# GpSimd takes low parts, weighted sums and normed rows of a gated attention and expert block; statistics of the second half three slots later

## The chip, the cores and the metric

One core of a Trainium2 chip runs the kernel. The metric is the device time in microseconds. Every time below comes from the runs of the kernel before, or from its one profiled execution. TensorE does matrix products, VectorE and ScalarE work on rows of 128 partitions, GpSimd (POOL in the profile) issues the indirect transfers and can do simple arithmetic on SBUF but not on PSUM, and SyncE (SP) issues the other transfers.

## The reference, cut to what matters

1024 tokens (4 x 256) of width 256. A softmax of normalised similarities is weighted and added to x; then a router picks 2 of 8 experts for each token, and shared experts of width 1024 see all tokens.

```python
kv  = k_v @ W_k.T + b_k
out = einsum('bij,bjd->bid', layernorm(x), kv)
sim = einsum('bid,bjd->bij', out, kv) * scale
sim = (sim - mean(sim)) * rsqrt(var(sim) + 1e-6) * gamma + beta
x   = x + tanh(g_xattn) * softmax(sim)
h   = layernorm(x)
logits = h @ router_w ;  top 2, scores = softmax(top 2)
combined = sum over the 2 of  score * (silu(h @ w1g) * (h @ w1u)) @ w2
shared = silu(h @ w_gate) * (h @ w_up) @ w_down
x   = x + tanh(g_ffn) * (combined + shared)
```

## The kernel before

**Tiles and halves.** The tokens are 8 tiles of 128 rows (NT), in two halves of 4 (HT). `x_sb` holds x and, later, x plus attention; `mid` (also `z_sb`) holds the softmax's numbers; `xT_sb` holds x transposed and later, as `h_sb`, the normed rows.

**Split numbers.** A product of float32 precision is made of three float16 ones. A matrix is split into a high part (`wsh`, `hTh`), rounded after a scale, and a low part (`wsl`, `hTl`), what the rounding lost. ScalarE writes the high parts (`shared_high`, L918; `hT_high`, L970), VectorE the low ones (`shared_low`, L591; `hT_low`, L631). The shared weights come raw into `raws`, in the memory of `w1l`: gate (m = 0) and up (m = 1), 1024 columns each, in 2 chunks of the contraction. Low parts are made in four groups g of 256 columns, 2 x 256 elements in a partition for each m; a high part covers half the columns.

**Slots.** TensorE works through 24 slots. For each half of the tokens there are 8 up slots (c = 0 to 7; 128 columns of gate and up, 12 matmuls of 128x512, L1235 to L1237) and then 4 down slots (L1251). Slots 0 to 7 are the first half's up slots. After an up slot ScalarE does the silu of the gate (L1025) and VectorE the product (`shared_product`, L651), which frees the two banks. Three bank pairs are there, but `turn` gives slots 3, 5 and 7 the pair of slot 0 and slots 4 and 6 that of slot 1: the matmuls of slot 6 wait for product 4 (`used`, `sact_ready`), those of slot 5 for product 3. Slots 2, 4 and 6 wait also for the low parts of their group (`lows_ready`). After slot 3 comes the router of the first half (L1138), after slot 6 the transposes of the second half (`trans_h(1)`, L1149), each of which waits for its tile of normed rows (`h_ready`).

**The start.** For the first half: statistics of the similarities, the root `rsqrt` (11 small instructions, each waiting for the one before), the softmax (`scored` L548, `largest` L552, exponentials L955), `weights` (1 / sum), the weighted sum `attended` (L569, one multiply-add on a tile), statistics (L574, L578), another root, offset (L583), normed rows (`normed`, L637), transposes, parts, slot 0. The second half's softmax runs beside the first slots. `steps_before` and `steps_after` are tables by slot that say what else VectorE and ScalarE do ahead of and behind that slot's own work: on VectorE `second_stats` after slot 0, `second_factor` (the root and offset) after slot 2, `normed(1)` after slot 3. `warm_up` matmuls on zeros keep TensorE busy while it would wait.

**Order.** Each engine runs its own program in order; everything else is semaphores. A wait that isn't met holds up all that stands behind it on its engine. After the slots, GpSimd gathers blocks of 128 tokens by expert (L401), and 23 blocks go through their expert (L1180, L1198, L1201); the gathers need the count of tokens by expert and all of `h_rows`, to which SyncE writes the low and high rows (`h_low`, L771) of both halves.

## Time and profile before

| | us |
|---|---|
| median of 3 runs | 223.57 |
| lowest, highest | 223.05, 226.22 |
| the profiled execution | 222.81 |
| its span | 221.0 |

The time of an execution is 1.8 us more than the span of its instructions. The profile is of one execution, taken by the hardware. PE is TensorE's matmuls, PEld its weight loads. A row's start counts from the span's start. The rows that matter stand in their own section below. An interval in brackets behind a row is idle time ahead of it, with what ended it.

### The profile page before, as it was taken

How to read it: one execution, taken by the hardware profiler on the slowest of the kernel's cores; microseconds unless marked ns; L12 is line 12 of the kernel's file. 1: busy time of each engine (PE TensorE's matmuls, PEld its weight loads, DVE VectorE, ACT ScalarE, POOL GpSimd, SP SyncE). 2: the span in 40 equal slices, each digit the busy share in tenths (PEclk: the TensorE clock that was granted, in tenths of full speed). 3: DMA queues.
4: the chain of work that ended last, by engine and by line, in shares of the span. 5: the costliest groups of instructions: out<-in, count | busy, mean ns of one | idle time of the engine just before them, and what ended most of it. 6: DMA issues, size and time to landing. Idle time of an engine off the chain costs nothing.

```text
span 221.0 us, 4145 instructions
## 1 busy us (share of the span) xinstructions
PE 204.7 (93%) x1156; PEld 127.4 (58%) x1156; DVE 158.1 (72%) x471; ACT 129.7 (59%) x216; POOL 66.6 (30%) x69
## 2 busy tenths in 40 slices
PE   7998579999999989999999999999999999999960
PEld 2564233364798634557776676556656766665640
DVE  2679899997589899699338778878786764444440
ACT  2237929637896084629197888788875344344420
POOL 6000000000000000056102366737086858535432
PEclk9999699999999999999999999999999999999998
DMA  6999900000221620249825888979748586554233
GB/s 175 309 429 423 373 7 0 0 1 3 95 96 28 259 95 0 46 191 217 264 93 154 262 164 247 183 156 266 100 80 119 92 129 89 90 98 49 24 33 43
DMA packets 21896, 30.32 MB, mean 137 GB/s; under 512 B 13778, under 2 KB 17234, under 8 KB 20466
## 3 DMA queue, kind: packets, MB, share of 16 engines
q1 hardware_dynamic: 17312, 23.75, 34.3%
q0 software_dynamic: 4416, 6.03, 19.6%
q10 hardware_dynamic: 146, 0.27, 0.5%
q8 instruction: 11, 0.18, 0.3%
q14 instruction: 11, 0.09, 0.2%
HBM read 21.39 MB, written 5.64 MB: 122 GB/s over the span
## 4 chain that ended last, share of the span: by engine, by line
PE 69%; DVE 23%; ACT 2%; issue 2%; POOLq 1%; DVEq 0%
PE bank L1180 26%; PE bank L1198 8%; PE bank L1251 7%; PE bank L1201 4%; PE bank L1188 4%; PE bank L1235 4%; PE bank L1237 4%; PE bank L1236 4%; PE bank L1069 3%; DVE wsl L591 2%; DVE w1l L492 2%; DVE early L651 2%; PE bank L1138 2%; DVE mid L548 1%; DVE w2l L497 1%
## 5 line engine op out<-in xcount | busy, mean ns | idle before, releaser
L401 POOL DMA_INDIRECT mid<-h_rows,rows x23 | 25.7, 1116 | 111.1 <-DVE rows L766 91.2
L1180 PE MATMUL bank<-w1h,mid 128*128 x184 | 59.0, 379 | 0.0
L426 POOL DMA_INDIRECT out_rows<-early,rows x23 | 37.2, 1617 | 38.4 <-DMA out_rows<-early,rows 29.4
L1180 PE MATMUL bank<-w1l,mid 128*128 x92 | 34.9, 379 | 0.0
L815 DVE SCALAR_TENSOR_TENSOR xT_sb<-bank,act_e,sg 128x512 f32<-128x512 f32 x23 | 17.3, 750 | 20.7 <-PE bank L1180 20.7
L1251 PE MATMUL bank<-wd_sb,early 128*128 128x256 f32 x128 | 29.0, 382 | 0.4 <-DVE early L651 0.4
L1180 PEld LDWEIGHTS bank<-w1h,mid 128*128 128x128 f16 x184 | 18.4, 100 | 18.5
L1251 PEld LDWEIGHTS bank<-wd_sb,early 128*128 128x128 f32 x128 | 24.0, 190 | 4.6 <-DVE early L651 1.3
L997 ACT ACTIVATE sg<-bank,silu_e 128x512 f32<-128x512 f32 x23 | 15.8, 687 | 18.0 <-PE bank L1180 18.0
L1235 PE MATMUL bank<-hTh,wsh 128*128 128x512 f16 x64 | 24.3, 379 | 1.9 <-DVE x_sb L833 0.8
L1237 PE MATMUL bank<-hTh,wsl 128*128 128x512 f16 x64 | 24.2, 379 | 0.0
L1236 PE MATMUL bank<-hTl,wsh 128*128 128x512 f16 x64 | 24.2, 379 | 0.0
L1040 ACT ACTIVATE early<-bank,y_f 128x256 f32<-128x256 f32 x23 | 10.8, 468 | 20.4 <-PE bank L1201 19.2
L1198 PE MATMUL bank<-w2h,early 128*128 x88 | 20.5, 273 | 0.2 <-DVE early L845 0.2
L1198 PE MATMUL bank<-w2l,early 128*128 x88 | 20.5, 273 | 0.0
L492 DVE SCALAR_TENSOR_TENSOR w1l<-stage,wscale,w1h 128x1024 f16<-128x1024 f32 x16 | 20.3, 1276 | 0.0
L901 ACT ACTIVATE w1h<-stage,wscale 128x1024 f16<-128x1024 f32 x16 | 17.4, 1138 | 2.1 <-DVE wscale L472 2.1
L845 DVE SCALAR_TENSOR_TENSOR early<-early,bank 128x512 f16<-128x512 f16 x22 | 15.1, 685 | 3.7 <-ACT early L1032 3.4
L891 ACT ACTIVATE w1h<-stage 128x1024 f16<-128x1024 f32 x16 | 16.7, 1045 | 0.0
L855 DVE SCALAR_TENSOR_TENSOR early<-bank,y_f,early 128x256 f32<-128x256 f32 x23 | 11.0, 479 | 7.1 <-ACT early L1040 7.1
L1069 PE MATMUL bank<-warm 128*128 128x512 bf16 x43 | 14.0, 492 | 1.3 <-DVE warm L512 1.3
L1032 ACT ACTIVATE early<-bank 128x512 f16<-128x512 f32 x22 | 13.1, 597 | 3.0 <-issue 2.0
(212 smaller groups left out, 323.3 us busy)
## 6 DMA issues: line engine op xcount, KB each, us to landing
stage<-in_w SPq DMA_DIRECT2D x8, 1024.0 KB, 5.2
stage<-in_w SPq DMA_DIRECT2D x8, 512.0 KB, 5.6
xT_sb<-in_xT SPq DMA_DIRECT2D x2, 512.0 KB, 6.9
x_sb<-in_x SPq DMA_DIRECT2D x2, 512.0 KB, 8.2
w1l<-in_wg SPq DMA_DIRECT2D x1, 1024.0 KB, 10.8
w1l<-in_wu SPq DMA_DIRECT2D x1, 1024.0 KB, 12.6
wd_sb<-in_wd SPq DMA_DIRECT2D x1, 1024.0 KB, 19.4
h_rows<-w2l SPq DMA_DIRECT2D x2, 512.0 KB, 2.6
```

The costliest lines, as they stand in the source:

```text
L401: pool.indirect_dma_start(out=xg[b % NX], out_offset=None, in_=h_dram, in_offset=bass.IndirectOffsetOnAxis(ap=rows[:, b:b + 1], axis=0)).t ...
L426: pool.indirect_dma_start(out=out, out_offset=bass.IndirectOffsetOnAxis(ap=rows[:, b:b + 1], axis=0), in_=ysb[b % 3], in_offset=None, comp ...
L492: dve.scalar_tensor_tensor(w1l[:, e, k, :], stage[:, e % 2, k * F2:(k + 1) * F2], wscale[:, e, 0:1], w1h[:, e, k, :], ALU.mult, ALU.subtra ...
L815: dve.scalar_tensor_tensor(act[:, :], bank[2][:, :], act_e[:, bass.ds(e, 1)], sg, ALU.mult, ALU.mult).then_inc(act_ready, 1)
L901: se.activation(w1h[:, e, k, :], stage[:, e % 2, k * F2:(k + 1) * F2], ACT.Copy, scale=wscale[:, e, 0:1]).then_inc(high1_ready, 1)
L1069: pe.matmul(bank[b][:, :], warm[:, 0:P], warm[:, :], start=True, stop=True)
L1180: last = pe.matmul(bank[(0, 2)[side]][:, :], x_[s][:, k * P:(k + 1) * P], w_[:, bass.ds(e, 1), k, side * F:(side + 1) * F].rearrange("p a ...
L1198: pe.matmul(y[:, 0:D], aTh[:, c * P:(c + 1) * P], w_[:, bass.ds(e, 1), c, :].rearrange("p a d -> p (a d)"), start=(c == 0 and w_ is w2h), ...
L1235: pe.matmul(b[:, :], wh_, hTh[:, k, cols], start=(k == 0), stop=False)
L1236: pe.matmul(b[:, :], wh_, hTl[:, k, cols], start=False, stop=False)
L1237: last = pe.matmul(b[:, :], wl_, hTh[:, k, cols], start=False, stop=(k == KC - 1))
L1251: last = pe.matmul(bank[Y_BANK[n_down % 3]][:, 0:D], saT[:, m, c * P:(c + 1) * P], wd_sb[:, m, :], start=(m == 0), stop=(m == SC - 1))
```

## The change

**What it does.**
- GpSimd makes the low parts of groups 1 to 3, for gate and up: a scale of the raw weights in place, a wait, a subtraction (12 instructions). VectorE keeps group 0.
- GpSimd makes the second half's weighted sums: a product and a sum for each of 4 tiles; VectorE only computes the factor `einv` and signals it (`einv_ready`).
- GpSimd makes the second half's normed rows (4) and both halves' low rows for `h_rows` (`h_low_here`, 2 instructions each).
- VectorE takes the second half's statistics after slot 3 and not after slot 0, the root after slot 4 and not after slot 2.
- ScalarE makes two of the first half's four normed tiles (`ACT_TILES`). Its order at the start is another: the first square of the raw weights ahead of the second half's keys, the second behind the squares of similarities; three high parts ahead of the normed tiles, and the fourth (up, second half of the columns) after slot 1.
- VectorE does the first softmax with the first maximum one step earlier and the weights in two pairs. The second shared exponent and scale are done between the small steps of the root.
- TensorE does the first half's similarities ahead of the second half's values. It has 12 and 6 warming matmuls where it had 10, 12 and 8. Slot 0 has its matmuls in another order (`first_up`): those on `hTh` first, those on `hTl` last. Slots 2, 4 and 6 wait for GpSimd (`lows_here_ready`).

**The order on GpSimd, ahead of the first gather.** The second half's work stands behind all the low parts (`w1l` is here the raw weights, `mid` the softmax's numbers). This is the changed kernel:

```order
30 L416 TENSOR_SCALAR w1l<-w1l,wscale_s 128x2x256 [waits highs_ready0]
31 L419 TENSOR_TENSOR wsl<-w1l,wsh 128x2x256 [waits scaleds_here]
32 L416 TENSOR_SCALAR w1l<-w1l,wscale_s 128x2x256 [waits highs_ready1]
33 L419 TENSOR_TENSOR wsl<-w1l,wsh 128x2x256 [waits scaleds_here]
38 L434 TENSOR_SCALAR mid<-mid,einv 128x256 [waits einv_ready]
39 L434 TENSOR_SCALAR mid<-mid,einv 128x256
40 L437 TENSOR_TENSOR x_sb<-mid,x_sb 128x256 [waits weighted]
45 L439 TENSOR_TENSOR x_sb<-mid,x_sb 128x256 [waits weighted]
46 L443 TENSOR_SCALAR xT_sb<-x_sb,rh,offh 128x256 [waits x1_ready,rh_ready]
47 L443 TENSOR_SCALAR xT_sb<-x_sb,rh,offh 128x256 [waits x1_ready] x3
```

None of these was on GpSimd before. Row 32 is group 2's up part, which needs the fourth high part of ScalarE.

**VectorE from the second softmax's end.** Before, it did the low parts, the sums and product 0, and the statistics came next:

```order
96 L591 SCALAR_TENSOR_TENSOR wsl<-w1l,wscale_s,wsh 128x2x256 [waits highs_ready] x2
97 L565 RECIPROCAL einv<-esum 128x4 [waits exp_ready]
98 L566 TENSOR_SCALAR einv<-einv,tanhs 128x4 [waits dve_step]
99 L569 SCALAR_TENSOR_TENSOR x_sb<-mid,einv,x_sb 128x256 [waits dve_step]
100 L569 SCALAR_TENSOR_TENSOR x_sb<-mid,einv,x_sb 128x256 x3
101 L651 SCALAR_TENSOR_TENSOR early<-bank,up_f,sg 128x512 [waits ssilu_ready]
102 L574 BN_STATS stats<-x_sb 128x6 [waits x1_ready] x4
```

In the changed kernel the same place reads:

```order
99 L691 RECIPROCAL einv<-esum 128x4 [waits exp_ready]
100 L692 TENSOR_SCALAR einv<-einv,tanhs 128x4 [waits dve_step]
101 L696 SCALAR_TENSOR_TENSOR early<-bank,up_f,sg 128x512 [waits ssilu_ready]
102 L696 SCALAR_TENSOR_TENSOR early<-bank,up_f,params 128x512 [waits ssilu_ready]
103 L696 SCALAR_TENSOR_TENSOR early<-bank,up_f,xT_sb 128x512 [waits ssilu_ready]
104 L696 SCALAR_TENSOR_TENSOR early<-bank,up_f,sg 128x512 [waits ssilu_ready]
105 L626 BN_STATS stats<-x_sb 128x6 [waits x1_ready] x4
109 L696 SCALAR_TENSOR_TENSOR early<-bank,up_f,params 128x512 [waits ssilu_ready,dve_step]
110 L495 TENSOR_SCALAR r_y<-var 128x4
```

The statistics stand behind products 0 to 3 and ahead of product 4, and `x1_ready` is now GpSimd's signal.

The diff, cut:

```diff
@@ -402,6 +406,43 @@
+            count = [0]
+            def shared_low_here(g, m):
+                cols = slice(g * GW, (g + 1) * GW)
+                raw = raws[:, m * NS:(m + 1) * NS].rearrange("p (k f) -> p k f", k=KC)[:, :, cols]
+                pool.wait_ge(highs_ready[m], g // 2 + 1)
+                pool.tensor_scalar(raw, raw, wscale_s[:, m:m + 1], None, ALU.mult).then_inc(scaleds_here, 1)
+                count[0] += 1
+                pool.wait_ge(scaleds_here, count[0])
+                pool.tensor_tensor(wsl[:, m, :, cols], raw, wsh[:, m, :, cols], ALU.subtract).then_inc(lows_here_ready, 1)
+            def h_low_here(hf):
+                tiles = slice(hf * HT, (hf + 1) * HT)
+                pool.wait_ge(h_high_ready, hf + 1)
+                pool.wait_ge(hT_done, KC * (hf + 1))
+                pool.tensor_scalar(h_sb[:, tiles, :], h_sb[:, tiles, :], H_SCALE, None, ALU.mult).then_inc(h_scaled, 1)
+                pool.wait_ge(h_scaled, hf + 1)
+                pool.tensor_tensor(h_parts[:, tiles, 1, :], h_sb[:, tiles, :], h_parts[:, tiles, 0, :], ALU.subtract).then_inc(h_low_ready, 1)
+            for g in range(1, GROUPS):
+                for m in range(2):
+                    shared_low_here(g, m)
+            pool.wait_ge(einv_ready, 1)
+            for t in range(HT, NT):
+                pool.tensor_scalar(z_sb[:, t, :], z_sb[:, t, :], einv[:, t:t + 1], None, ALU.mult).then_inc(weighted, 1)
+                if t > HT:
+                    pool.wait_ge(weighted, t - HT)
+                    pool.tensor_tensor(x_sb[:, t - 1, :], z_sb[:, t - 1, :], x_sb[:, t - 1, :], ALU.add).then_inc(x1_ready, 1)
+            pool.wait_ge(weighted, HT)
+            pool.tensor_tensor(x_sb[:, NT - 1, :], z_sb[:, NT - 1, :], x_sb[:, NT - 1, :], ALU.add).then_inc(x1_ready, 1)
+            pool.wait_ge(rh_ready, 2)
+            for t in range(HT, NT):
+                pool.wait_ge(x1_ready, t + 1)
+                pool.tensor_scalar(h_sb[:, t, :], x_sb[:, t, :], rh[:, t:t + 1], offh[:, t:t + 1], ALU.mult, ALU.add).then_inc(h_ready, 1)
+            for hf in range(2):
+                h_low_here(hf)
...
@@ -601,29 +651,25 @@
             dve.wait_ge(x_in[1], 16)
-            between = [x_stats(t) for t in range(HT, NT)]
-            rsqrt(rs[:, 0:HT], var[:, 0:HT], 0, HT, between, negative=True)
-            assert not between
-            softmax_in(0, HT)
+            rsqrt(rs[:, 0:HT], var[:, 0:HT], 0, HT, [x_stats(t) for t in range(HT, NT)], negative=True)
+            softmax_first()
             x_variance(HT, NT)
-            shared_exponent(0)()
-            settle()
+            weights(0, 2, [shared_exponent(0)])
             shared_scale(0)()
-            weights(0, HT)
-            for t in range(HT):
-                attended(t)()
-            shared_exponent(1)()
+            attended(0)()
+            attended(1)()
+            weights(2, HT)
+            attended(2)()
+            attended(3)()
             for t in range(HT):
                 stats_of(t)
-            settle()
-            shared_scale(1)()
             settle()
...
             link(dve.scalar_tensor_tensor(var[:, HT:NT], ssim[:, HT:NT], 1.0 / TB, cvar[:, HT:NT], ALU.mult, ALU.add))
-            rsqrt(rh[:, :], var[:, :], 0, NT)
+            idle = lambda: None
+            rsqrt(rh[:, :], var[:, :], 0, NT, [idle] * 3 + [shared_exponent(1), idle, shared_scale(1)])
             norm_offset(0, HT)
-            link(dve.tensor_scalar(rs[:, HT:NT], rh[:, HT:NT], -1.0, None, ALU.mult))
...
@@ -633,18 +679,17 @@
                 dve.wait_ge(rh_ready, hf + 1)
-                for t in range(hf * HT, (hf + 1) * HT):
+                for t in range(hf * HT, hf * HT + (HT if hf else HT - ACT_TILES)):
                     dve.tensor_scalar(h_sb[:, t, :], x_sb[:, t, :], rh[:, t:t + 1], offh[:, t:t + 1], ALU.mult, ALU.add).then_inc(h_ready, 1)
...
             hT_low(0)
-            shared_low(1)
+            link(dve.tensor_scalar(rs[:, HT:NT], rh[:, HT:NT], -1.0, None, ALU.mult))
             softmax_in(HT, NT)
-            shared_low(2)
-            weights(HT, NT)
-            for t in range(HT, NT):
-                attended(t)()
+            dve.wait_ge(exp_ready, NT)
+            link(dve.reciprocal(einv[:, HT:NT], esum[:, HT:NT]))
+            dve.tensor_scalar(einv[:, HT:NT], einv[:, HT:NT], tanhs[:, 0:1], None, ALU.mult).then_inc(einv_ready, 1)
...
@@ -782,7 +821,6 @@
             steps_before = {
-                8: [lambda: h_low(1)],
                 9: [lambda: low1_of(0, 0)],
...
@@ -791,11 +829,8 @@
             steps_after = {
-                0: [second_stats],
-                2: [second_factor],
-                3: [lambda: normed(1)],
-                4: [lambda: shared_low(3)],
-                5: [lambda: h_low(0)],
+                3: [second_stats],
+                4: [second_factor],
                 6: [lambda: hT_low(1)],
...
@@ -943,11 +978,11 @@
             values(1)
+            shared_square(0)
             keys(1)
...
             se.activation(tanhs[:, :], gates, ACT.Tanh).then_inc(tanh_ready, 1)
-            shared_square(0)
...
@@ -956,13 +991,18 @@
             exponentials(0, HT)
-            shared_square(1)
             for t in range(HT, NT):
...
                 se.activation(z_sb[:, t, :], sim_of(t), ACT.Square, accum_out=ssim[:, t:t + 1]).then_inc(ssim_ready, 1)
-            for m in range(2):
-                shared_high(m, 0)
+            shared_square(1)
+            shared_high(0, 0)
+            shared_high(0, 1)
+            shared_high(1, 0)
+            se.wait_ge(rh_ready, 1)
+            se.wait_ge(x1_ready, HT)
+            for t in range(HT - ACT_TILES, HT):
+                se.activation(h_sb[:, t, :], x_sb[:, t, :], ACT.Identity, scale=rh[:, t:t + 1], bias=offh[:, t:t + 1]).then_inc(h_too_ready, 1)
...
@@ -1207,13 +1250,30 @@
             norm_shared(0)
-            warm_up(10, 7)
+            warm_up(12, 7)
             pe.wait_ge(scales_ready, 1)
             pe.wait_ge(exp_ready, HT)
-            warm_up(12, 7)
+            warm_up(6, 7)
             trans_h(0)
-            warm_up(8, 7)
+            def first_up():
+                gate, up = bank[G_BANK[0]][:, :], bank[U_BANK[0]][:, :]
+                for m, b in ((0, gate), (1, up)):
+                    for k in range(KC):
+                        pe.wait_ge(hTh_ready, k + 1)
+                        pe.wait_ge(highs_ready[m], 1)
+                        pe.matmul(b, wsh[:, m, k, 0:P], hTh[:, k, 0:512], start=(k == 0), stop=False)
+                    pe.wait_ge(lows_ready, m + 1)
+                    for k in range(KC):
+                        pe.matmul(b, wsl[:, m, k, 0:P], hTh[:, k, 0:512], start=False, stop=False)
+                for k in range(KC):
+                    pe.wait_ge(hTl_ready, k + 1)
+                    for m, b in ((0, gate), (1, up)):
+                        last = pe.matmul(b, wsh[:, m, k, 0:P], hTl[:, k, 0:512], start=False, stop=(k == KC - 1))
+                last.then_inc(sup_done, 1)
...
@@ -1222,20 +1282,23 @@
                         pe.wait_ge(hT_ready, KC)
-                    if hf == 0 and c % 2 == 0:
-                        pe.wait_ge(lows_ready, 2 * (c // 2 + 1))
+                    if hf == 0 and c in (2, 4, 6):
+                        pe.wait_ge(lows_here_ready, c)
                     if hf and c in (1, 2):
                         pe.wait_ge(sum_ready, HT)
-                    if n_up in (0, SC):
+                    if n_up == SC:
                         pe.wait_ge(hTl_ready, KC * (hf + 1))
                     cols = slice(hf * 512, (hf + 1) * 512)
-                    for m, b in ((0, bank[G_BANK[turn(hf, c)]]), (1, bank[U_BANK[turn(hf, c)]])):
+                    if n_up == 0:
+                        first_up()
+                    for m, b in () if n_up == 0 else ((0, bank[G_BANK[turn(hf, c)]]), (1, bank[U_BANK[turn(hf, c)]])):
                         for k in range(KC):
...
                             last = pe.matmul(b[:, :], wl_, hTh[:, k, cols], start=False, stop=(k == KC - 1))
-                    last.then_inc(sup_done, 1)
+                    if n_up:
+                        last.then_inc(sup_done, 1)
                     n_up += 1
```

## Rows read from the trace of the kernel before

**Rows 1.** Page, part 1: busy us (share of the span), instructions.

```profile
PE 204.7 (93%) x1156; PEld 127.4 (58%) x1156; DVE 158.1 (72%) x471; ACT 129.7 (59%) x216; POOL 66.6 (30%) x69
```

**Rows 2.** Chain of waits, ahead of slot 0: start us, us, what.

```profile
30.16 1.38 DVE xT_sb L637 x4
31.54 1.32 DVE wsl L591 x2
32.86 1.20 DVE hTl L631 x2
```

**Rows 3.** TensorE's timeline: start us, us, engine, line, op [idle before].

```profile
24.63 0.56 PE L1123 MATMUL bank<-sumsq_s,ones 128*128 128x1 f32 x2 [2.67 <-ACT wsh L911]
...
30.63 1.41 PE L1149 MATMUL bank<-ident,xT_sb 128*128 128x128 f32 x8 [1.52 <-DVE xT_sb L637]
...
34.21 0.38 PE L1235 MATMUL bank<-hTh,wsh 128*128 128x512 f16 x1 [0.45 <-DVE hTl L631]
...
36.79 0.38 PE L1235 MATMUL bank<-hTh,wsh 128*128 128x512 f16 x1
...
46.73 0.38 PE L1235 MATMUL bank<-hTh,wsh 128*128 128x512 f16 x1
...
52.46 0.38 PE L1235 MATMUL bank<-hTh,wsh 128*128 128x512 f16 x1 [0.39 <-DVE wsl L591]
...
55.05 1.04 PE L1149 MATMUL bank<-ident,xT_sb 128*128 128x128 f32 x8
...
56.06 0.38 PE L1235 MATMUL bank<-hTh,wsh 128*128 128x512 f16 x1
```

**Rows 4.** Waits of TensorE: engine line waited for: us, times, longest.

```profile
PE bank L1235 <- DVE x_sb L833: 0.8, 1, 0.8
```

**Rows 5.** VectorE's timeline, 25 to 54 us.

```profile
25.23 0.16 DVE L503 TENSOR_SCALAR nexp_s<-bank 128x1 int32<-128x1 int32 x1 [0.42 <-PE bank L1123]
...
35.30 0.87 DVE L548 SCALAR_TENSOR_TENSOR mid<-bank,rs,params 128x256 f32<-128x256 f32 x2
...
40.04 1.67 DVE L569 SCALAR_TENSOR_TENSOR x_sb<-mid,einv,x_sb 128x256 f32<-128x256 f32 x4
...
43.72 0.38 DVE L578 BATCH_NORM_AGGREGATE mvh<-stats 128x2 f32<-128x6 f32 x4
...
45.66 0.16 DVE L454 TENSOR_SCALAR r_y<-var 128x4 int32<-128x4 int32 x1
...
47.84 0.16 DVE L583 SCALAR_TENSOR_TENSOR offh<-rh,mvh 128x4 f32<-128x4 f32 x1
...
50.91 1.40 DVE L591 SCALAR_TENSOR_TENSOR wsl<-w1l,wscale_s,wsh 128x512 f16<-128x512 f32 x2
...
53.50 1.22 DVE L771 SCALAR_TENSOR_TENSOR w2l<-xT_sb,w2l 128x1024 f16<-128x1024 f32 x1
```

**Rows 6.** ScalarE's timeline, 34 to 41 us.

```profile
34.59 2.18 ACT L918 ACTIVATE wsh<-w1l,wscale_s 128x1024 f16<-128x1024 f32 x2
...
39.13 1.28 ACT L1025 ACT_TABLE_LOAD   x1
...
41.01 0.68 ACT L1025 ACTIVATE params<-bank,up_f 128x512 f32<-128x512 f32 x1
```

**Rows 7.** GpSimd's timeline, the first 5 us.

```profile
0.85 0.94 POOL L376 MEMSET early<- 1x1024 f32 x1
...
3.63 0.26 POOL L392 IOTA steps<- 128x64 f32 x1
...
4.04 0.30 POOL L395 TENSOR_SCALAR_AFFINE_SELECT ident<-ident 128x128 f32<-128x128 f32 x1 [0.15 <-POOL steps L392]
...
4.29 0.30 POOL L397 TENSOR_SCALAR_AFFINE_SELECT before<-before 128x128 bf16<-128x128 bf16 x1
```

**Rows 8.** Busy us by stretch; then PEclk, DMA share, GB/s.

```profile
22.00:24.40 2.40, 0.00 (x0) 0.00 (x0) 2.23 (x12) 2.40 (x7) 0.00 (x0) 0.98 1.03 425
...
24.40:27.70 3.30, 3.07 (x9) 1.45 (x10) 2.74 (x16) 3.30 (x11) 0.00 (x0) 0.50 0.86 329
```

44 lines of the change are left out of this document (27 added, 17 removed).

## The prediction

> **What bounds the kernel now.** I read the busy shares first. TensorE is busy 93% of the span [rows 1], so past the start the kernel is a queue of matmuls, and a change moves the end only by making TensorE wait more or less. The chain of waits says where it waits today: before the shared experts' first slot the time belongs to the other engines, and the chain runs through VectorE's normed rows, its two shared low parts and its two transposed low parts [rows 2]. TensorE's timeline gives the posts [rows 3]: transposes of the first half at 30.63, slot 0 at 34.21, slot 1 at 36.79, slot 4 at 46.73, slot 6 at 52.46, transposes of the second half at 55.05, slot 7 at 56.06. A slot is 12 matmuls of 0.216 us, 2.6 us. Behind slot 7 the longest wait of TensorE until the blocks of tokens is 0.8 us, for a row sum that comes behind VectorE's work on the counts [rows 4]. That work starts when TensorE's prefix has come, so it moves with TensorE, and I let a shift at slot 7 stand at the end: nothing behind it is timed by a clock of its own.
>
> **The start: a gain of 2.1 us at slot 0.** The second shared exponent no longer stands ahead of the statistics, where VectorE waited 0.42 us [rows 5]; the weights now come in two pairs, which puts 0.2 us back. Net, the normed rows start at 29.8 in place of 30.16 [rows 2]. ScalarE takes two of the four tiles, two of VectorE's 0.345 us (a quarter of 1.38 [rows 2]), so the transposes end near 31.1 rather than 31.9, and the first high part comes at 31.7. Slot 0 before waited for the low part, until 34.21 [rows 3]. Now it starts on high parts: one matmul at 31.75, and from 32.3, with the second high part, eleven more: 32.3 + 11 x 0.216 = 34.7 as its end, against 36.79. VectorE's low parts (31.9 to 33.2) come in time for the last four. So **-2.1 us**; the ends are 0 (each earlier part is late by as much) and -2.1.
>
> VectorE then goes straight to the second half's softmax, at 33.4 in place of 35.30 [rows 5], since the second group's low pair (1.40 us) is GpSimd's. ScalarE has no high parts ahead of the exponentials, so its table load starts at 37.2 instead of 39.13 [rows 6], gate 1's activation ends at 39.8, and the one high part that it still owes, of the up weights' second half, ends at 40.8 (half of the pair's 2.18 [rows 6]). TensorE does slots 1 to 3 and the router and reaches slot 4 at 44.3, 2.4 us ahead of 46.73, and slot 5 ends at 49.5.
>
> **GpSimd: a new chain.** VectorE gives up 3 shared low pairs of 1.40, four weighted sums of together 1.67, four normed tiles and two low parts of 1.22 [rows 5], near 10 us, cheap cover where VectorE had idle time. GpSimd gets 12 instructions on 512 elements, then 8 on 256 for the sums. Every multiply-add is two instructions there, with a wait between. No such instruction is in the trace, so I bound it. Below: a memset writes 1024 elements in 0.94 us, 0.92 ns each [rows 7]. Above: an affine select, one input, starts its follower 0.25 us later and takes 0.30 for 128 elements, 2.3 ns each, and a two-input one at most twice that, 4.7 ns. I take 1.2 ns and a fixed 0.06 for one input (between the memset and the select less its fixed part), hence 0.67 us for 512 and 0.37 for 256; and 2.2 ns for two inputs, 1.2 and 0.62. That is nearer to the select, whose kind of work it is. A wait on itself costs 0.15 us [rows 7].
>
> The first low pairs of group 1 and half of group 2 fall in GpSimd's empty time. Then its order makes it wait: group 2's up part needs ScalarE's last high part, at 40.8. From there: three parts x (0.67 + 1.2 + 0.3) = 6.5, to 47.4; then four products and four sums, 4 x 0.37 + 4 x 0.62 + 0.3 = 4.3, to 51.7. TensorE wants its low parts for slot 6 at 49.5: in time.
>
> **The wait that this adds.** VectorE takes the second half's statistics after product 3 (ready near 44) and holds there until the last sum. Behind it stand product 4 and the root. Statistics of the last tile, four aggregates and the variance take 1.0 us (0.38 of it the aggregates [rows 5]): 52.7. Product 4, 0.67: 53.3. Slot 6 of TensorE writes the banks that product 4 reads, so it starts at 53.3 and not at 49.5; before, 52.46 [rows 3]. All of the start's gain is gone there and 0.85 us more. The root and offset took from 45.66 to 48.0 [rows 5], 2.3 us: factors at 55.6. GpSimd's four normed tiles, 0.1 + 4 x 0.37: 57.2, and TensorE's last transposes and the norm put slot 7 at 57.7, against 56.06: **+1.65 us**.
>
> The clock adds to it. Before, TensorE stood 2.67 us until 24.63 [rows 3], and from 24.4 to 27.7 the granted clock was 0.50, 1.2 of 2.4 GHz [rows 8]; TensorE got through nine instructions in 3.3 us. The new stand at slot 6 is 3.8 us. If the clock is down again for the first 3.1 us of slot 6, seven matmuls fill them, the rest takes 1.0, and slot 6 ends at 57.4; the eight transposes (1.04 [rows 3]) cannot hide then in the wait for rows, and slot 7 starts at 58.6: **+2.5 us** in all. I take this one, as the stand is longer than the one that lost the clock.
>
> The second half's two low parts cost GpSimd 1.3 + 2.3 + 0.3 each, and end near 66; the raw weights behind them in SyncE's queue wait for VectorE's low part at about 70 in any case, and the gathers come at 95. Nothing. The fewer warming matmuls (18 in place of 30) leave stands of 2.1 and 2.4 us, shorter than the 2.67; nothing, with 1.5 us as its upper end.
>
> **Sum.** -2.1 -0.3 (slots 2 to 4) + 4.9 (taken back between slots 4 and 7) = +2.5. The profiled execution took 222.81 (span 221.0), so 225.3 against itself; it lies 0.76 below the median of the three runs, 223.57, and by the median I forecast **226.1 us**, 1.1% slower. Of this kernel a measurement tells about 2%, 4.5 us, from no change.
>
> **Rivals.**
> *The gain stays (faster than before).* Place: the wait of VectorE for the last sum. It costs nothing if the sums and the variance are there when product 4 could first run, so that product 4 ends by 49.5: the last sum by 47.9. From 40.8 that leaves 7.1 us for work that I price at 10.8, so it decides at 0.66 of my prices; the memset's price for everything gives 3 x 1.25 + 8 x 0.24 + 0.3 = 6.0, which does it. Then slot 6 starts near 49.5, the factors at 51.8, slot 7 at 53.6: -2.5, **221.1 us**. For it: the lower bound. Against it: a memset reads nothing. Anything between 0.66 and 1 gives a share.
>
> *Two engines in each other's way.* GpSimd's first low part starts when ScalarE's first high part is there, at 27.2, beside VectorE's root, and its second at 29.8, beside VectorE's low pair for slot 0. If a GpSimd instruction of 1.2 us holds VectorE up once in the root and once in that pair, slot 0 gains little and everything behind, ScalarE's last high part too, comes 2 us later: +4.5, **228.1 us**. The trace has no moment in which both read large tiles, so it says nothing for or against. The Trainium skill has it (SBUF — State Buffer, "Who interferes with whom"): a VectorE instruction with two inputs in SBUF and a GpSimd instruction that reads SBUF exclude each other, whoever starts first. By that rule the root's small products and the low pair, whose raw and high parts both lie in SBUF, would be held, and the products of the slots, which read a bank, would not. No run here shows it yet.
>
> *GpSimd is slower than I take it.* At 1.3 of my prices the sums come 3.2 us later, the normed tiles 0.4 later: +6, **229.7 us**. At the upper ends (1.2 and 2.4 us for 512) it is three parts x 3.9 + 7.5 from 40.8 to 60, and slot 7 at 67: +11, 234.6. The Trainium skill (GPSIMD Engine Reference, "3.1 Elementwise — side-by-side cycle accounting") measures 4497 ns for a two-input add of 2048 elements; by that a 512 add is near 1.1 to 1.2 us, an estimate, and the sum would be the forecast's.
>
> *It does not do what it says* is out: in the order of the instructions GpSimd has the 28 new ones ahead of its first gather.
>
> **Chances.** The forecast, 0.45, in a range of its own of 224.5 to 227.8. The gain kept in whole or in good part 0.18. Engines in each other's way 0.20. GpSimd slower 0.17. The range for 8 in 10 goes from 221.0 to 230.0: it leaves out the far end of the slow case and a little below the kept gain. Faster by over 2% (under 219.1) needs more than any term offers: 0.03. Slower by over 2% (above 228.0): half of the engines' case and most of the slow one, 0.25. Within 2%: 0.72.
>
> **What would show it.** A stand of TensorE of 3 to 4 us ahead of slot 6, released by VectorE's product, which in turn waited for GpSimd's last sum; slot 0 ending near 34.7; GpSimd's 512-element instructions at 0.67 and 1.2 us; the granted clock at 0.50 just behind the stand. The forecast is wrong if slot 6 starts without a wait (then the sums were cheap), if slot 0 ends after 36 (the start gained nothing, and VectorE's small instructions near 28 are longer than 0.17), or if slot 7's lead or lag is not found again at the end.

## The result: 6.4% slower

| | us | mean granted clock |
|---|---|---|
| before, median of 4 | 224.46 (223.05 to 226.22) | 0.987 in the profiled one |
| the change, median of 4 | 236.77 (236.33 to 238.68) | 0.928 to 0.949 |
| ratio | 1.064 [1.060, 1.068] | |

The ratio is of fast runs alone and stands for some 14 us. The two medians, 12.3 us apart, give 1.055: two of the four executions of the kernel before took 225.35 and 226.22, and on the chips of the experiments below its median is 222.9 to 223.3.

The forecast was 226.1 in a range up to 230.0, so it missed by 10.7 us. The profiled execution took 238.68 (span 236.9), the longest of the four by 1.5 us, against 222.81.

The page of the change, part 1 (busy us) and the granted clock in 40 slices:

```profile
PE 211.7 (89%) x1143; PEld 131.1 (55%) x1144; DVE 152.6 (64%) x455; ACT 130.3 (55%) x218; POOL 103.2 (44%) x97
PEclk9755777999869999999999999999999999999997
```

Against [rows 1] GpSimd's busy time went from 66.6 to 103.2 us, while VectorE's fell by 5.5 only, though some 10 us of work left it. TensorE is busy for longer with 13 matmuls fewer: the clock is low in part of slices 2 to 7, 11 and 12.

TensorE's timeline of the change (start us, us, engine, line, op, out<-in, idle before):

```profile
37.73 0.44 PE L1192 MATMUL bank<-ident,xT_sb 128*128 128x128 f32 x2 [3.48 <-DVE xT_sb L683]
...
39.80 1.10 PE L1267 MATMUL bank<-hTh,wsh 128*128 128x512 f16 x2 [0.54 <-ACT hTh L1010]
...
43.73 0.38 PE L1297 MATMUL bank<-hTh,wsh 128*128 128x512 f16 x1
...
66.06 0.61 PE L1297 MATMUL bank<-hTh,wsh 128*128 128x512 f16 x1 [7.51 <-DVE early L696]
...
70.47 1.04 PE L1192 MATMUL bank<-ident,xT_sb 128*128 128x128 f32 x8
...
71.49 0.38 PE L1297 MATMUL bank<-hTh,wsh 128*128 128x512 f16 x1
```

Post by post against [rows 3]: slot 0 is 5.6 us later, slot 1 (43.73, was 36.79) 6.9, slot 6 13.6, slot 7 15.4, and the end 15.9. So nearly everything is lost in two places: **ahead of slot 1**, 6.9 us, and **at slot 6**, where TensorE stands for 7.5 us for product 4 (6.7 us more) and then takes 1.8 us more for the slot itself. Behind slot 7 the lag stays.

The stand at slot 6, seen from VectorE:

```profile
60.31 0.43 DVE L626 BATCH_NORM_STATS2 stats<-x_sb 128x6 f32<-128x256 f32 x1 [7.14 <-POOL x_sb L437]
...
64.17 0.43 DVE L626 BATCH_NORM_STATS2 stats<-x_sb 128x6 f32<-128x256 f32 x1 [0.25 <-POOL x_sb L439]
...
65.25 0.75 DVE L696 SCALAR_TENSOR_TENSOR early<-bank,up_f,params 128x512 f32<-128x512 f32 x1
```

and ScalarE's last high part, which GpSimd's chain waits for:

```profile
48.19 1.15 ACT L953 ACTIVATE wsh<-w1l,wscale_s 128x1024 f16<-128x1024 f32 x1
```

and from GpSimd:

```profile
34.34 1.17 POOL L419 TENSOR_TENSOR wsl<-w1l,wsh 128x512 f16<-128x512 f32 x1
...
49.43 1.56 POOL L416 TENSOR_SCALAR w1l<-w1l,wscale_s 128x512 f32<-128x512 f32 x1 [5.87 <-ACT wsh L953]
51.08 1.15 POOL L419 TENSOR_TENSOR wsl<-w1l,wsh 128x512 f16<-128x512 f32 x1
...
57.77 1.82 POOL L434 TENSOR_SCALAR mid<-mid,einv 128x256 f32<-128x256 f32 x2
59.56 0.72 POOL L437 TENSOR_TENSOR x_sb<-mid,x_sb 128x256 f32<-128x256 f32 x1
...
63.42 0.72 POOL L439 TENSOR_TENSOR x_sb<-mid,x_sb 128x256 f32<-128x256 f32 x1
68.36 2.16 POOL L443 TENSOR_SCALAR xT_sb<-x_sb,rh,offh 128x256 f32<-128x256 f32 x4 [4.22 <-DVE offh L635]
```

Read upward from product 4 (L696 at 65.25): it stood behind the statistics, these behind the sums (L437 and L439, the last at 63.42), these behind three low parts, which started at 49.43, when ScalarE's last high part had come. GpSimd's scaling of 512 elements takes **1.56 us**, not 0.67; the subtraction 1.15, as priced. A product of 256 takes 0.92, not 0.37.

Busy us by stretch, and the granted clock (third column from the end):

```profile
8.80:25.00 16.20, 15.52 (x40) 8.83 (x38) 9.00 (x39) 4.79 (x11) 0.00 (x0) 0.50 1.02 424
...
62.70:69.50 6.80, 3.44 (x9) 1.25 (x10) 4.69 (x21) 0.00 (x0) 2.58 (x6) 0.52 0.00 0
```

The second stretch takes in the end of the stand; slot 6's first nine matmuls follow each other every 0.43 us and not every 0.216, which is a clock of 0.50, 1.2 of 2.4 GHz. The clock is 0.50 also from 8.8 to 25 us, ahead of all that was moved to GpSimd.

### The profile page after: what moved, and what is told of

It reads as the page before. It is cut to its first block, busy times and chain, and to the rows that moved or that the text cites. A ratio compares the mean times of both kernels' runs of the same rounds, so it can differ in the third digit from the quotient of the medians.

```text
span 236.9 us, 4142 instructions
## 1 busy us (share of the span) xinstructions
PE 211.7 (89%) x1143; PEld 131.1 (55%) x1144; DVE 152.6 (64%) x455; ACT 130.3 (55%) x218; POOL 103.2 (44%) x97
## 4 chain that ended last, share of the span: by engine, by line
PE 67%; DVE 17%; POOL 6%; ACT 3%; DMA 2%; issue 2%; POOLq 1%; DVEq 0%
PE bank L1223 25%; PE bank L1241 8%; PE bank L1314 6%; PE bank L1244 4%; PE bank L1231 4%; PE bank L1297 3%; PE bank L1133 3%; PE bank L1298 3%; PE bank L1299 3%; PE bank L1141 2%; DMA early<-in_ctx_w 2%; POOL w1l L416 2%; PE bank L1122 2%; POOL mid L434 2%; POOL wsl L419 1%
## 5 line engine op out<-in xcount | busy, mean ns | idle before, releaser
L467 POOL DMA_INDIRECT out_rows<-early,rows x23 | 36.6, 1590 | 36.8 <-DMA out_rows<-early,rows 22.0
L405 POOL DMA_INDIRECT mid<-h_rows,rows x23 | 27.8, 1207 | 50.5 <-DVE rows L811 30.6
L1297 PE MATMUL bank<-hTh,wsh 128*128 128x512 f16 x60 | 23.5, 391 | 8.6 <-DVE early L696 7.5
L416 POOL TENSOR_SCALAR w1l<-w1l,wscale_s 128x512 f32<-128x512 f32 x6 | 9.5, 1579 | 35.8 <-ACT wsh L953 35.8
L1298 PE MATMUL bank<-hTl,wsh 128*128 128x512 f16 x60 | 23.5, 392 | 0.0
L1299 PE MATMUL bank<-hTh,wsl 128*128 128x512 f16 x60 | 23.4, 390 | 0.0
L1080 ACT ACTIVATE early<-bank,y_f 128x256 f32<-128x256 f32 x23 | 10.7, 466 | 20.0 <-PE bank L1244 18.8
L1297 PEld LDWEIGHTS bank<-hTh,wsh 128*128 128x128 f16 x60 | 6.3, 105 | 16.4 <-DVE early L696 8.0
## 6 DMA issues: line engine op xcount, KB each, us to landing
w1l<-in_wu SPq DMA_DIRECT2D x1, 1024.0 KB, 11.6
```

Of the source, the lines that this page charges most:

```text
L405: pool.indirect_dma_start(out=xg[b % NX], out_offset=None, in_=h_dram, in_offset=bass.IndirectOffsetOnAxis(ap=rows[:, b:b + 1], axis=0)).t ...
L467: pool.indirect_dma_start(out=out, out_offset=bass.IndirectOffsetOnAxis(ap=rows[:, b:b + 1], axis=0), in_=ysb[b % 3], in_offset=None, comp ...
L1297: pe.matmul(b[:, :], wh_, hTh[:, k, cols], start=(k == 0), stop=False)
L1298: pe.matmul(b[:, :], wh_, hTl[:, k, cols], start=False, stop=False)
L1299: last = pe.matmul(b[:, :], wl_, hTh[:, k, cols], start=False, stop=(k == KC - 1))
```

## Experiments

A is the first theory and B its rival, as each text ahead of a run states them. In brackets behind a ratio stands its 95% interval, always against the kernel before, run on the same chip. A difference between medians of two experiments compares chips too, and is good to 1 or 2 us. Where profiled executions are compared, the time from slot 1 to slot 6 holds the stand and leaves out the start: it was 15.67 us before and is 22.33 in the change.

### Products, sums and normed rows back to VectorE

```diff
-            for t in range(HT, NT):
-                pool.tensor_scalar(z_sb[:, t, :], z_sb[:, t, :], einv[:, t:t + 1], None, ALU.mult).then_inc(weighted, 1)
-            ...
+            weights(HT, NT)           # VectorE, as in the kernel before
+            for t in range(HT, NT):
+                attended(t)()
             steps_after = {
-                3: [second_stats],
-                4: [second_factor],
+                0: [second_stats],
+                2: [second_factor],
+                3: [lambda: normed(1)],
```

> The changed kernel with the named part undone: VectorE does the second half's weighted sums and normed rows again, its statistics after slot 0, the root after slot 2, the normed rows after slot 3; GpSimd keeps the shared low parts of groups 1 to 3 and the low rows. Theory A (the wait of VectorE for GpSimd's last sum costs 9 us of the loss, 66.06 against 57 for slot 6, and the later rows 1 to 2 more; the start costs the rest): slot 6 starts without the wait of 7.5 us, the time is 9 to 11 us below the changed kernel, 226 to 228. Theory B (most of the loss is the start and TensorE's clock there, the wait only fills time that would be lost to the low parts of group 3): 233 or more, with a new wait of slot 6 for GpSimd's low parts (they ended at 57.8 in the changed kernel, when slot 5 did, so under 1 us).

227.08, ratio 1.018 [1.007, 1.029]. That gives 9.7 of the 12.3 us back. In the profiled executions, 12.2 us apart, the stand and its clock make 7.6 of it (slot 1 to slot 6 takes 16.54 us, slot 6 itself 3.61 and not 5.43). The other part, slot 1 at 38.48 and not 43.73, is the start, where this execution kept its clock until 26 us. So the wait for the sums is the greater loss. Its trace shows a second one, VectorE beside GpSimd:

```profile
26.94 1.57 POOL L416 TENSOR_SCALAR w1l<-w1l,wscale_s 128x512 f32<-128x512 f32 x1 [22.37 <-ACT wsh L942]
28.59 1.15 POOL L419 TENSOR_TENSOR wsl<-w1l,wsh 128x512 f16<-128x512 f32 x1
```

```profile
28.77 1.00 DVE L491 SCALAR_TENSOR_TENSOR r_q<-r_p,var 128x8 f32<-128x8 f32 x1
...
31.21 1.81 DVE L671 TENSOR_SCALAR xT_sb<-x_sb,rh,offh 128x256 f32<-128x256 f32 x2
32.95 1.83 DVE L631 SCALAR_TENSOR_TENSOR wsl<-w1l,wscale_s,wsh 128x512 f16<-128x512 f32 x2
```

An instruction on 8 elements for each partition, 0.17 us elsewhere, takes 1.00 and ends at 29.77; GpSimd's subtraction went from 28.59 to 29.74. Two normed tiles take 1.81 (0.74 without GpSimd), the low pair 1.83 (1.41). It comes again in the second half's root, where two small instructions take 1.09 and 0.62, and in its four normed tiles, 2.86 for 1.37.

### More warming matmuls

```diff
-            warm_up(13, 7) ... warm_up(12, 7) ... warm_up(6, 7)
+            warm_up(21, 7) ... warm_up(16, 7) ... warm_up(22, 7)
```

> The changed kernel with 21, 16 and 22 warming matmuls where it has 13, 12 and 6, all else the same. Theory A (the start was late because TensorE stood 1.3 us from 6.0 to 7.4, waiting for the context, its clock then was 0.50 until 25, and the similarities took 3.8 us and not 1.9, with VectorE waiting for them): with the stand covered the similarities take 1.9 us, slot 0 starts near 33 and not at 39.8, and the time falls by 6 to 8 us, to 229 to 231. Theory B (the order of the start is late in itself: ScalarE's square ahead of the keys, similarities ahead of the values): the clock is 1.00 and slot 0 still starts after 37.

235.34, ratio 1.056 [1.051, 1.061]: 1.4 us less than the change. The clock fell nonetheless, from about 15 to 28 us, though behind its first matmul TensorE never stood for more than 0.7 us ahead of that. So neither theory holds as written: the start's stands are a small part.

### The order of the start alone

On the kernel before, `values(1)` behind the first similarities on TensorE, and ScalarE's first square of the raw weights ahead of the keys:

```diff
-            values(1)
             for t in range(HT):
                 similarity(t)
+            values(1)
```

> The kernel before with two edits of the change alone: TensorE does the first half's similarities ahead of the second half's values, and ScalarE's first square of the raw weights stands ahead of the second half's keys. Theory B (this order costs the start its 6 us): 228 to 230. Theory A (the clock does, by chance of when the context arrives): within 1 us of the kernel before, 223 to 225, unless the profile shows a clock of 0.50 from 9 us on, which then is 5 to 6 us more.

223.33, ratio 1.001 [0.998, 1.004]. The order costs nothing in the median. The profiled execution, 226.12, is the slowest of the ten; it lost its clock near 8 us, with this order alone and no work on GpSimd.

### Four forms of GpSimd's scaling

```diff
-  pool.tensor_scalar(raw, raw, wscale_s[:, m:m + 1], None, ALU.mult)
+  pool.tensor_scalar(to, raw, wscale_s[:, m:m + 1], 0.0, ALU.mult, ALU.add)
```

`to` is `raw` itself or an unused tile, each with one and with two operations, so four forms in all.

> The changed kernel with GpSimd's scale of 512 elements in four forms: in place with one operation (as it was, 1.57 us), in place with two (times the factor, plus 0), into another buffer with one, into another buffer with two; and the products of 256 in place, every second one with two operations. In the changed kernel a scale in place with one operation took 3.1 ns an element and the normed rows, two operations and into another buffer, 2.1. Theory A (in place is slow): the form into another buffer takes 1.1 us, with one operation or two. Theory B (one operation with a factor from memory runs slower code than two): both forms with two operations take 1.1 us and both with one 1.57. Theory C (what made the difference is the size or the moment, VectorE beside it): all four alike.

A single execution, 230.9. GpSimd's timeline (L423 and L445 one operation, L421 and L443 two; output `w1l` in place, `w2h` elsewhere):

```profile
26.82 1.57 POOL L423 TENSOR_SCALAR w1l<-w1l,wscale_s 128x512 f32<-128x512 f32 x1 [22.25 <-ACT wsh L964]
...
43.59 0.69 POOL L421 TENSOR_SCALAR w2h<-w1l,wscale_s 128x512 f32<-128x512 f32 x1 [8.47 <-ACT wsh L964]
...
45.62 0.69 POOL L421 TENSOR_SCALAR w1l<-w1l,wscale_s 128x512 f32<-128x512 f32 x1
...
47.66 1.56 POOL L423 TENSOR_SCALAR w2h<-w1l,wscale_s 128x512 f32<-128x512 f32 x1
...
50.55 0.92 POOL L445 TENSOR_SCALAR mid<-mid,einv 128x256 f32<-128x256 f32 x1
51.45 0.48 POOL L443 TENSOR_SCALAR mid<-mid,einv 128x256 f32<-128x256 f32 x1
```

Where the output lies makes no difference. The form does: **a multiply alone takes 1.56 us, a multiply and an add of 0.0 take 0.69** (256 elements: 0.92 and 0.48). My 0.67 was the price of the form with more in it.

### The changed kernel with two operations everywhere

```diff
-  ..., wscale_s[:, m:m + 1], None, ALU.mult)
+  ..., wscale_s[:, m:m + 1], 0.0, ALU.mult, ALU.add)
```

The products and the scaling in the rows' low parts are written so too: 12 instructions in all, two of which, those of the rows, multiply by a constant.

> The changed kernel, with each of GpSimd's 18 scalings by a tensor factor written as two operations in one instruction (multiply, then add 0.0) and not as one. Theory A (the one-operation form is what is slow on GpSimd: 1.57 us at 512 elements and 0.92 at 256, against 0.70 and about 0.48 with two operations): behind ScalarE's last high part GpSimd's three low parts take 3 x (0.70 + 1.16 + 0.2) = 6.2 us instead of 8.4, and products and sums 4 x 0.48 + 4 x 0.72 = 4.8 instead of 6.3; slot 6's wait shrinks from 7.5 to near 4 us, and the time is 4 to 5 us below the changed kernel's 236.8, near 232. Theory B (what holds GpSimd is the port it shares with VectorE, and not its own instruction): the scalings stay over 1.2 us beside VectorE's work, and the time stays within 1.5 us of 236.8.

229.22, ratio 1.031 [1.027, 1.036]: 7.6 us less than the change. The chain from the last high part to the last sum takes 10.3 us (43.57 to 53.90) instead of 14.7, and slot 6 waits 2.9 us.

The chain explains 4.4 to 4.6 (slot 1 to slot 6 takes 17.76 us, not 22.33). What is more than that lies in the start (slot 1 at 38.05, not 43.73), where this profiled execution kept its clock and that of the change had not, and 0.5 us in slot 6 itself.

### The last high part ahead of the exponentials

```diff
             hT_copy(0)
+            shared_high(1, 1)
             exponentials(HT, NT)
             ...
-                1: [lambda: shared_high(1, 1)],
```

> The changed kernel, with ScalarE's fourth high part (the up weights' second half) ahead of the second half's exponentials rather than behind gate 1's activation. Theory A (GpSimd stands for that high part 5.9 us, and its chain of three low parts, products and sums then ends as late as it does): the low parts go on without a stand, the last sum comes 4 to 5 us earlier, slot 6's wait goes from 7.5 to about 3 us, and the time is near 231 to 232. Theory B (the exponentials, 1.1 us later, and VectorE's reciprocal behind them set the products' start, and GpSimd's own work fills the rest): the gain is under 2 us, 235 to 237.

227.93, ratio 1.024 [1.017, 1.031]: 8.9 us less. The interval overlaps with that of the two operations, so the medians do not say which repair is worth more. The traces do: slot 1 to slot 6 takes 15.05 us, which is 7.3 less than in the change, against 4.6 there. This is the greater lever; the rest of the 8.9 is the start again (slot 1 at 39.58). ScalarE's high part had stood behind gate 1's activation and so behind TensorE; GpSimd, with its slow form kept, now begins the last three low parts after 2.3 us of idle time and not 5.9, and stands no more behind that; the last sum ends at 52.7, and slot 6 waits 0.24 us:

```profile
54.63 0.39 PE L1297 MATMUL bank<-hTh,wsh 128*128 128x512 f16 x1 [0.24 <-DVE early L696]
```

### Both repairs

The two diffs above together.

> The changed kernel with both repairs: GpSimd's scalings as two operations and ScalarE's fourth high part ahead of the second half's exponentials. Alone they gave 229.2 and 227.9 us. Theory A (both act on the one chain that ends in the last sum, and once it ends before slot 5 does, near 52, nothing more is to be had): the last sum comes at 46 to 48, slot 6 starts without a wait beyond 0.5 us, and the time is 225 to 227, most of what is left above 224 being GpSimd beside VectorE ahead of slot 0. Theory B (the two add up in full, 7.6 and 8.9 off 236.8): 221 or less.

225.48, ratio 1.012 [1.007, 1.016]. The sums end at 49.2, somewhat behind A's 46 to 48, but nothing waits for them. As A has it: together 11.3, not 7.6 + 8.9 = 16.5. There is no wait at slot 6. What is left ahead of slot 0 is VectorE's work beside GpSimd's, and its low pair is longer than in the first experiment:

```profile
28.44 1.01 DVE L495 TENSOR_SCALAR r_y<-var 128x8 int32<-128x8 int32 x1
...
31.77 1.05 DVE L683 TENSOR_SCALAR xT_sb<-x_sb,rh,offh 128x256 f32<-128x256 f32 x2
32.75 2.81 DVE L643 SCALAR_TENSOR_TENSOR wsl<-w1l,wscale_s,wsh 128x512 f16<-128x512 f32 x2
```

The low pair takes 2.81 us beside the fast form, 1.83 beside the slow one, 1.41 alone.

### GpSimd held back until VectorE's start is over

The kernel of the first experiment, with one wait more:

```diff
+            pool.wait_ge(hTl_ready, KC)
             for g in range(1, GROUPS):
```

> As the kernel with sums, products and normed rows back on VectorE (227.1 us, slot 0 at 35.1), and GpSimd begins its first low part only when VectorE's two transposed low parts of the first half are done, so that the two are never at work together ahead of slot 0. Theory A (GpSimd beside VectorE lengthens the root's small products, 1.00 and 0.57 instead of 0.17, the two normed tiles, 1.81 instead of 0.69, and the low pair): these go back to 0.17, 0.69 and 1.4, slot 0 starts 2 to 3 us earlier, at 32 to 33; slot 2 waits for GpSimd's first two low parts, 5.6 us behind slot 0, for under 1 us, and the time is 1 to 3 us below 227.1. Theory B (the lengthening comes from the slow start and the clock, and not from GpSimd): the small products stay above 0.4 us, slot 0 stays at 35, and the time is 227 or, with the wait at slot 2, more.

225.68, ratio 1.014 [1.008, 1.019], 1.0 us below that experiment by the ratios, which is within their intervals. The small instructions are 0.17 us, two normed tiles 0.74, the low pair 1.41: A's mechanism is shown. But slot 0 starts at 34.68 and not at 32 to 33, since the clock was 0.50 from 15 to 28 us in this execution, and the collision has moved: VectorE's four sums, now beside the low parts, take 3.08 us and not 1.67:

```profile
41.05 3.08 DVE L610 SCALAR_TENSOR_TENSOR x_sb<-mid,einv,x_sb 128x256 f32<-128x256 f32 x4
```

### Nothing by GpSimd

All of it by VectorE at the places of the kernel before; the edits at the start stay, and the last high part stands ahead of the exponentials.

```diff
-                        pe.wait_ge(lows_here_ready, c)
+                        pe.wait_ge(lows_ready, 2 * (c // 2 + 1))
```

> The edits at the start alone, slot by slot as in the changed kernel (two of the normed tiles by ScalarE, slot 0 on high parts first, one exponent and the weights in two pairs, fewer warming matmuls), with ScalarE's high parts all ahead of the exponentials, and every low part, product, sum and normed row by VectorE at the places of the kernel before. GpSimd does none of them. Theory A (the start's edits gain what the prediction says, 2.1 us at slot 0's end, and only GpSimd beside VectorE took it away): slot 0 starts at 32 to 33 and ends near 35, the root's small products are 0.17, and the time is 221 to 222 against 223.3 to 224.5. Theory B (the start's gain is eaten by TensorE's stands with fewer warming matmuls, at a clock of 0.50): slot 0's end is near 37, and the time 223.5 to 225.

224.20, ratio 1.002 [0.998, 1.007]. **No gain from the edits at the start, and no loss.** Of ten executions four lie at 222.1 to 222.8 with a clock of 0.976 and more, five at 224.8 to 225.8 with 0.951 to 0.953. The profiled one is of the five, and its clock fell at 14 to 15 us; the fall comes with 2.8 us.

### The same, kept warm

Warming matmuls 17, 19 and 10 in place of 13, 12 and 6.

> As the kernel with nothing by GpSimd (224.2 us, its executions either near 222.4 at a mean clock of 0.976 to 0.985 or near 225.2 at 0.951 to 0.953), with 17, 19 and 10 warming matmuls in place of 13, 12 and 6. Theory A (the start's edits gain about 2 us at slot 0, and lose it where TensorE's stand of 1.4 us for the context is followed by a clock of 0.50 until past 26 us): the stand of 1.4 goes to 0.5, no execution is near 225, and the time is 221.5 to 222.5. Theory B (the clock's fall does not hang on that stand): executions near 225 at 0.95 come as often as before, and the median stays within 0.7 of 224.

223.12, ratio 1.002 [0.998, 1.005]. The first stand was 0.40 us and not 1.4, and yet four of twelve executions lie at 224.8 to 225.5 with 0.959 to 0.961. The median is 0.2 us outside what B allows, but B's reason holds: the fall near 14 us does not hang on that stand. Four of twelve against five of ten is too few to say that it comes more seldom. The added matmuls do something else: slot 0 runs at 1.00, from 34.93 to 37.80, 2.9 us.

### Low parts alone by GpSimd, fast form, held back, kept warm

```diff
+            pool.wait_ge(hTl_ready, KC)
-  ..., None, ALU.mult)
+  ..., 0.0, ALU.mult, ALU.add)
+            shared_high(1, 1)
```

with products, sums and normed rows by VectorE as in the first experiment, and 17, 19 and 10 warming matmuls.

> GpSimd keeps the six shared low parts and the two low parts of the rows, as two operations each, and starts them only behind VectorE's first transposed low parts; products, sums and normed rows by VectorE, the fourth high part early, warming matmuls 17, 19 and 10. Theory A (with the slow form and the side-by-side work gone the change has a gain left): slot 0 starts at 32 to 33, slot 2 doesn't wait (first two low parts 4.1 us behind slot 0's start, wanted after 5.2), and the time is 221 to 222.5, at or below the kernel with nothing by GpSimd. Theory B (GpSimd beside VectorE still lengthens VectorE's second softmax and sums, and TensorE waits for a product at slots 2 to 6): 223.5 to 225.

228.83, ratio 1.024 [1.019, 1.029]: outside both theories, and the most telling of all. It differs from the kernel just above, run on the same chip, only in who computes the low parts (the six shared ones and the two of the rows) and when, and that costs **5.7 us** by the medians, 5.0 by the ratios. VectorE's weighted sums in this kernel (the profiled execution, 230.42, was the longest of the six):

```profile
43.01 4.30 DVE L610 SCALAR_TENSOR_TENSOR x_sb<-mid,einv,x_sb 128x256 f32<-128x256 f32 x4
```

and in the one with nothing by GpSimd (1.67 in the warmed kernel too):

```profile
42.08 1.67 DVE L603 SCALAR_TENSOR_TENSOR x_sb<-mid,einv,x_sb 128x256 f32<-128x256 f32 x4
```

These sums read two tiles in SBUF while GpSimd's low parts follow on each other. Product 0 behind them is late (47.23, was 43.67), and so is slot 3:

```profile
48.03 0.39 PE L1287 MATMUL bank<-hTh,wsh 128*128 128x512 f16 x1 [4.26 <-DVE early L685]
```

### Products, sums and normed rows alone by GpSimd

The kernel with nothing by GpSimd, and on GpSimd

```diff
+                pool.tensor_scalar(z_sb[:, t, :], z_sb[:, t, :], einv[:, t:t + 1], 0.0, ALU.mult, ALU.add).then_inc(weighted, 1)
```

with the sums and normed rows of the change, the statistics behind product 3, and VectorE's last low pair behind the root.

> As the kernel with nothing by GpSimd (224.2 us), but the second half's products and sums, as two operations in one instruction, and its normed rows by GpSimd, with the statistics behind product 3 as in the changed kernel: GpSimd does that alone, and none of the low parts. Theory A (what costs is the large low parts beside VectorE ahead of the sums, not the sums): nothing runs on GpSimd ahead of slot 0, its products and sums take 4.9 us from about 42 and end near 47, before VectorE asks for them near 48, slot 6 waits under 1 us, and the time is within 1 us of 224.2. Theory B (any GpSimd work on large tiles costs VectorE as much as it saves it): VectorE's third low pair beside the sums takes 2.8 us instead of 1.41 and a product comes late by as much; slot 7 is later by 2 us, and the time is 226 or more.

225.91, ratio 1.012 [1.008, 1.015]: neither. The sums are there at 45.3, ahead of VectorE's statistics at 46.47, and its low pair beside them takes 1.41, for here it is GpSimd that is held: its first two products take 1.93, not 0.93. But the loss is real and comes from the late statistics: the root ends later, and behind it in my placing stands the last low pair, for which TensorE waits 2.7 us at slot 6. GpSimd's four normed tiles, beside that pair and the rows' low part that VectorE does behind it, take 4.13 us instead of 2.15, so the hindrance goes both ways:

```profile
53.27 4.13 POOL L440 TENSOR_SCALAR xT_sb<-x_sb,rh,offh 128x256 f32<-128x256 f32 x4 [8.02 <-DVE offh L629]
...
54.63 0.38 PE L1301 MATMUL bank<-hTh,wsh 128*128 128x512 f16 x1 [2.71 <-DVE wsl L637]
```

Its profiled execution is also the one that shows the edits at the start undisturbed: no GpSimd, and a clock of 1.00 until 26 us.

```profile
29.64 0.74 DVE L677 TENSOR_SCALAR xT_sb<-x_sb,rh,offh 128x256 f32<-128x256 f32 x2
...
32.55 1.10 PE L1271 MATMUL bank<-hTh,wsh 128*128 128x512 f16 x2 [0.47 <-ACT hTh L1014]
...
37.11 0.38 PE L1301 MATMUL bank<-hTh,wsh 128*128 128x512 f16 x1
```

The granted clock there (third column from the end):

```profile
28.00:36.50 8.50, 6.75 (x20) 2.89 (x19) 7.36 (x24) 5.55 (x8) 0.00 (x0) 0.50 0.01 2
```

Slot 0 starts 1.66 us ahead of the kernel before, and then takes 4.56 us and not 2.58, at half the clock: slot 1 is 0.3 us later.

## Why the prediction was wrong, step by step

- **The place was right.** The stand is at slot 6, released by VectorE's product 4, which waited behind the statistics for GpSimd's last sum, and the clock is 0.50 behind it. So was the tail: end less slot 7's start is 166.8 us before, 167.2 in the change, and 166.5 to 167.9 in the profiled executions of the twelve experiments.
- **GpSimd's one-input price: a mis-sized term.** Taken 0.67 and 0.37 us, measured 1.56 and 0.92. I put it between a memset and an affine select less its fixed part, and took "one input" for the kind of the work; neither row was a scaling by one operation. My own upper ends (1.2 and 2.4 for 512) didn't hold it either. Two inputs, 1.2 and 0.62, measured 1.15 and 0.72. From the last high part to the last sum I had 10.8 us; it took 14.7, 3.9 more. This is the whole error at slot 6: the forecast stand of 3.8 us and these 3.9 make 7.7, and it was 7.5. The Trainium skill (GPSIMD Engine Reference, "4.1 Engine selection") calls one input on GpSimd roughly line-rate; here, 512 elements took 1.56 us in one operation, longer than the subtraction of two inputs, so the trace disagrees, and only the form with two operations comes near.
- **The last high part.** I had it at 40.8 and the low parts waiting there; it came at 49.4, 8.6 late, as slot 1 was (43.7 for 34.7): the start's lateness below, carried through gate 1's activation. Counted from slot 1 it came as I had it (5.7 us behind it, forecast 6.1), so its lateness moved TensorE and GpSimd alike and added nothing to the stand. That this activation stands ahead of the feed of GpSimd's chain was in my text, but as a time and not as a lever; moving the one instruction took 7.3 us off between slot 1 and slot 6.
- **The start, -2.1: failed, and this is the larger error.** Slot 0 ended at 43.7, not 34.7. Against the kernel before, its start is 5.6 us later: 6.3 for the clock, 1.0 for GpSimd beside VectorE, less 1.7 that the edits gain; and it lasts 1.35 us longer. (1) The clock was 0.50 from 8.8 to 25 us in this execution: the statistics start at 31.19, against 24.6 to 25.0 in the five profiled executions that kept it. Of the thirteen profiled executions with the new order eight lost the clock before 16 us and five did not; what makes it fall there **stays open**. GpSimd's work does not do it, as it had none between 5 and 26 us in any of them. The order alone costs nothing in the median (1.001), and taking away the first stand did not help (the warmed kernel). (2) GpSimd beside VectorE. With the same start of the statistics, 24.91, and the clock at 0.50 in both, slot 0 begins at 35.10 beside GpSimd in the first experiment and at 32.55 without it in the last: 2.5 us. In the trace of the change it begins 8.6 us behind the statistics, against 7.6 in the last experiment: 1.0 us. (3) "Fewer warming matmuls: nothing" was wrong: after stands of 2.9 us and more ahead of the transposes slot 0 runs at 0.50, wholly in the last experiment (4.56 us instead of 2.58) and in part in the change (3.93). With 19 and 10 warming matmuls it ran at 1.00, but in that execution, with the clock down before, the second sum of squares came at 30.57, behind the matmuls. My upper end of 1.5 us was near to the 1.35 of the change; I took the other end.
- **Rivals.** "Two engines in each other's way", 0.20, is real. Ahead of slot 0 it cost 1.0 us in the trace of the change and 2.5 in the first experiment, around my 2; where VectorE does the second half's sums, which I had not thought of, it cost up to 2.6 us more. By the rule that I cited from the Trainium skill (SBUF — State Buffer, "Who interferes with whom") VectorE waits for the whole of GpSimd's instruction if that began first. The trace agrees for the subtraction: VectorE's L491 ends at 29.77, GpSimd's at 29.74. For the slow scaling only in part: begun at 26.94, it held VectorE's L483 until 27.64, 0.7 us, and in the 0.9 us that it still ran the next small ones took 0.17 each. The products that read a bank stayed at 0.75 in every kernel, as that rule has it. "GpSimd is slower", 0.17, is real too, and I priced it at 1.3 times where one kind was 2.3 times. I took these two for alternatives. They came together.

What is which, by the ratios, each against the kernel before on its own chip: of the 14.2 us the two repairs take back 11.6, what is then left above the kernel with nothing by GpSimd is 2.1, and that kernel's own difference, 0.5, is within its interval. How much of the 11.6 is TensorE's clock at the start, which the repairs do not touch, is not shown: it differs from execution to execution, and each kernel has one trace.

**No version beats the kernel before.** The best of them (nothing by GpSimd; the same kept warm) are level with it at 1.002.

## What to carry to other kernels

Before an engine takes over work, time one instruction of each exact form on it: the number of operations in an instruction changed its price 2.3 times, and no neighbour in the trace told so. Then ask what reads two tiles in SBUF on VectorE while GpSimd works: idle time on GpSimd is no free cover for it, and a faster GpSimd can hinder more. And follow the feed of a moved chain back to its first input; here moving one activation out from behind a matmul slot was worth 7.3 us, and the cheaper arithmetic 4.6.

## What was unexpected of the hardware

- GpSimd's multiply by a factor for each partition, 512 elements of float32: one operation 1.56 us, two operations 0.69; 256 elements 0.92 and 0.48. By a constant, 1024 elements: 2.77 and 1.04.
- VectorE beside GpSimd: four two-input sums of 256 elements 1.67 us alone, 3.08 beside the slow form and subtractions, 4.30 beside the fast form; the pair of 512 elements 1.41, 1.83 and 2.81. The pair does not always suffer: in the trace of the change it took 1.40, with GpSimd's scaling and subtraction beside it. The four statistics, one input, took 1.39 to 1.40 beside GpSimd as well.
- GpSimd beside VectorE: four normed tiles 2.15 alone, 4.13 beside VectorE's two-input instructions.
- TensorE's clock fell to 0.50 between 8 and 16 us in eight of thirteen profiled executions; in four of these TensorE had not stood for more than 0.7 us since its first matmul. Of one kernel some executions have a low mean clock and others not. The statistics started at 24.6 to 25.0 us where the clock was kept and at 26.0 to 31.2 where it fell.
